# A four-stage SSM and MoE kernel on one Trainium2 core: 120 waits at the head of ScalarE's program, softmax and mixing diagonals between the first expert tiles

## The chip, the cores and the metric

One core of one Trainium2 chip. The metric is device time of one execution in microseconds (us); the kernel before took 726.38, 729.1 and 730.08 us in three runs, median 729.1.

## The reference

Four stages on x of 2048 tokens (four sequences of 512) by D = 256, fp32, each as residual and layernorm around a layer:

```python
    x = x + _layernorm(_L0_attn_ref(_layernorm(x), ...))   # selective scan, 16 states
    x = x + _layernorm(_L0_ffn_ref(_layernorm(x), ...))    # signs of activations times signs of centred weights
    x = x + _layernorm(_L1_attn_ref(_layernorm(x), ...))   # selective scan, 16 states
    x = x + _layernorm(_L1_ffn_ref(_layernorm(x), ...))    # mixture of experts
```

The last one is what the change is about:

```python
        scores = jax.nn.softmax(t @ gate_w.T, axis=-1)
        weights, indices = jax.lax.top_k(scores, TOP_K)          # 2 of 16 experts
        y = jnp.zeros_like(t)
        for e in range(N_EXPERTS):
            w_e = jnp.sum(jnp.where(indices == e, weights, 0.0), axis=-1)
            y = y + _swiglu(t, w1[e], w3[e], w2[e]) * w_e[:, None]
        z = _swiglu(t, sw1, sw3, sw2)                            # two shared experts, 352 wide together
        return (y + z).reshape(shape)
```

## The kernel before

The tokens are worked in 16 chunks of 128 (C), in four groups (Q) of four. Each engine has a program of its own, written out by hand and held together with semaphores: nothing schedules it, and the order of the source is the order on the engine. SP starts the plain DMAs, POOL (GpSimd) the indirect ones. In the setup, DVE (VectorE) and ACT (ScalarE) normalise x in turns: statistics, square root (`stage("std")`, ACT L760), reciprocal, scale. Two scans of some 175 us each follow with a short feed-forward stage between them, then gate logits and top-2.

The mixture has three parts. (1) `shared(0, 14)` on TensorE (PE), ACT and DVE: the shared experts for 14 of the chunks. A chunk is eight `up` matmuls in two groups g (L1220), on ACT a silu for each g (L920), on DVE a gate for each g (L617), three transposes (L1270), ACT's two copies of them into gatedT (L927, L928), six matmuls into ysum (L1277 to L1279) and ACT's copy into f_moe (L935). A chunk is spread over three steps, so that each step holds the `up` of chunk c, the transposes of c - 1 and the ysum of c - 2. Beside it DVE works out where each row goes, and POOL scatters the 2048 rows twice, 32 indirect DMAs (L1009), into x_sorted, ordered by expert; it starts when `slots_ready` comes, and is held back by `gated_ready`, 11 scatters to four chunks. (2) 47 tiles of 128 rows, each of one expert: SP loads a tile (L334, ring of LOADS = 4), PE transposes it (L1318), DVE copies it (`tile_in`, L701), PE does four `up` matmuls (L1220), ACT a silu (L948), DVE the gate (`tile_gate`, L705), PE two transposes (`turn`, L1224 and L1225), ACT two copies (`turned_out`, L942 and L943), PE four `down` matmuls (`tile_down`, L1228 and L1229), DVE the copy out (`tile_out`, L712), POOL the indirect store to y_tok (L1015). (3) `shared(14, 16)` for the last two chunks, then the mixing: for each chunk the shared part (L1284) and the two routed rows of each token, multiplied on PE by diagonal matrices that hold the gate weights (`routed_part`, L1292), the final norm and the store.

`run_tiles` is the same on each engine: six steps (LOADS + 2) written out, a loop of nine rounds of four tiles, and the rest written out. A step on DVE is

```python
                if i >= 0:
                    tile_gate(at, i)
                if i + 2 < TILES:
                    tile_in(at, i + 2)
                if i >= 1:
                    tile_out(at, i - 1)
                if at.m is None and 0 <= i < Q:
                    restore(i)
                elif at.m is None and i == Q:
                    softmax()
```

`restore` adds the mean back to the residual, four chunks at a time (L730). `softmax()` prepares the gate values on DVE (L402 to L406), `stage("softmax")` is the exp on ACT (L844), which needs another activation table than silu, so a table load stands ahead of it and behind it; `softmax_sums()` divides by the sums (L412 to L416). In before, exp stands behind the last tile, the sums behind that, and `mix_weights(q)` on ACT (L911) makes the 32 diagonals (128 x 128 each) in the tail, the first eight between silus of chunk 14, the other 24 behind chunk 15; they lie over the weights w2a in `arena`, so they wait for `ty_ready` of all tiles.

Of the kernel before, what the change touches and what calls it, by code (L numbers as in the profile page):

```python
# [11 lines left out]
P = 128  # L12
# [4 lines left out]
C = T // P  # L17
# [20 lines left out]
ZERO_TILES = 2  # L38
SHARED_CHUNKS, ROW_STORES = 4, 11


def sandwich_kernel(nc, x, eye, a_log, d_skip, w_in, w_dt, b_dt, gamma, beta, weight, bias, alpha,
# [3 lines left out]
    with ctx:  # L46
# [84 lines left out]
        inv_p = [(inv_p0[0], slice(0, C // 2)), (inv_p0[1], slice(C // 2, C)), (inv_p1, slice(0, C))]  # L131
        slot_part = sb("slot_part", [P, 2, C], U32)
# [39 lines left out]
        mix_diag = arena[:, 0:2 * C * P].rearrange("p (k c d) -> p k c d", k=2, c=C)  # L172
# [67 lines left out]
        combine = [("softmax", 0), ("gates", 1), ("gates", 2), ("m_stat", 0), ("m_norm", 0), ("m_stat", 1), ("m_norm", 1),  # L240
# [109 lines left out]
        def _(dve):  # L350
# [345 lines left out]
            token_rows()  # L696

# [16 lines left out]
            def tile_step(at, i):  # L714
                if i >= 0:
                    tile_gate(at, i)
                if i + 2 < TILES:
                    tile_in(at, i + 2)
                if i >= 1:
                    tile_out(at, i - 1)  # L720
                if at.m is None and 0 <= i < Q:
                    restore(i)
                elif at.m is None and i == Q:
                    softmax()
# [10 lines left out]
            for name, q in combine:  # L735
                if name == "softmax":
                    softmax_sums()
                elif name == "gates":
                    shared_gates(2 * (SHARED_FIRST + q) - shared_done[0])
                elif name == "m_stat":  # L740
                    dve.wait_ge(mixed, q + 1)
                    stat(None, q, mixing=True)
                elif name == "m_norm":
                    scale(name, q)
                else:
                    for c in range(q * CQ, (q + 1) * CQ, 2):
                        dve.wait_ge(m_normed, c + 2)
                        dve.tensor_tensor(X[:, c:c + 2, :], X[:, c:c + 2, :], f_moe[:, c:c + 2, :], ALU.add).then_inc(out_ready, 1)
# [3 lines left out]
        def _(act):  # L752
# [139 lines left out]

            for name, q in in_turn(into_ssm, range(Q)):
                stage(name, q, 0)
# [9 lines left out]
            def mix_weights(q):  # L904

                if q == 0:
                    act.wait_ge(weights_ready, 1)
                    act.wait_ge(ty_ready, TILES)
                for c in range(q * CQ, (q + 1) * CQ):
                    for k in range(2):  # L910
                        ins = act.activation(mix_diag[:, k, c, :], ident[:, :], ACT.Copy, scale=weights[:, c, k:k + 1])  # L911
                ins.then_inc(mix_ready, 1)

            def shared(lo, hi):
                for c in range(lo, hi + 2):
# [6 lines left out]
                    if hi == C and c == lo:  # L922
                        mix_weights(0)
# [7 lines left out]
                    if c - 2 >= lo:  # L931
                        if c == SHARED_FIRST + 1:
                            tile_step(Tile(), -1)
                        act.wait_ge(moe_ready, c - 1)
                        act.activation(f_moe[:, c - 2, :], ysum[c % 2][:, 0:D], ACT.Copy).then_inc(moe_copied, 1)  # L935
                    if lo == 0:
                        for r in range(CQ + 2 * c, min(CQ + 2 * c + 2, C)):
                            row_norm(r)
# [6 lines left out]
            def tile_step(at, i):  # L945
                if 0 <= i + 1 < TILES:
                    act.wait_ge(tup_ready, at(i + 2))
                    act.activation(silu[:, (i + 1) % 2, :], bank[(i + 1) % 2][:, 0:INTER], ACT.Silu).then_inc(tsilu_ready, 1)  # L948
                if i >= 0:
                    act.wait_ge(tgT_ready, at(i + 1))  # L950
                    turned_out(i % 2).then_inc(tgT_copied, 1)

# [3 lines left out]
            stage("softmax", 0, 2)  # L956
            shared(SHARED_FIRST, C)
            for q in range(1, Q):
                mix_weights(q)
# [60 lines left out]
        def _(pe):  # L1020
# [226 lines left out]
            def shared(lo, hi):  # L1247

                for c in range(lo, hi + 2):
                    if c >= hi and lo == 0:  # L1250
                        tiles_begin(c)
                    if c == INVERSE_AT + 1 and lo == 0:
                        inverse()
# [18 lines left out]
                    if c - 2 >= lo:  # L1272
                        k = c % 2
                        pe.wait_ge(gT_copied, c - 1)
                        if c >= 4:
                            pe.wait_ge(moe_copied, c - 3)
                        pe.matmul(ysum[k][:, 0:D], gatedT[:, k, 0, :], w2a[:, E, :], start=True, stop=False)  # L1277
# [8 lines left out]
            def routed_part(q):  # L1286

                pe.wait_ge(mix_ready, q + 1)
                pe.wait_ge(y_loaded[q], 16 * 2)
                for k in range(2):  # L1290
                    for c in range(q * CQ, (q + 1) * CQ):
                        ins = pe.matmul(mix(c), mix_diag[:, k, c, :], y_k[k][:, c, :], start=False, stop=k == 1,  # L1292
                                        skip_group_check=True)
                ins.then_inc(mixed, 1)
# [48 lines left out]
            tile_down(Tile(), TILES - 1)  # L1343
            pe.wait_ge(ty_copied, TILES)
# [38 lines left out]
def run_tiles(engine, step, begin=-2):  # L1383

    first = LOADS + 2
# [50 lines left out]
```

## Time and profile before

| what | value |
|---|---|
| three runs | 726.38, 729.1, 730.08 us |
| the profiled execution: its own time | 730.28 us |
| its span in the profile | 728.5 us |
| mean granted clock of TensorE | 0.941 |
| setup | 0 to about 55 us |
| scan 0, feed-forward, scan 1 | 55 to about 485 us |
| gate, routing, 14 shared chunks | 485 to 573 us |
| 47 tiles | 573 to 689.5 us |
| two shared chunks, mixing, norm, store | 689.5 to 728.5 us |

In the page's rows, PE is TensorE's matmul, PEld its weight load, DVE VectorE, ACT ScalarE, POOL GpSimd, SP the engine that starts plain DMAs. L with a number is a line of the kernel before; `out<-in` names tiles, where `bank` is PSUM, and `rings`, `arena` and `w_sb` are SBUF areas that several tiles share. In the chain of waits a row is a start, a length and what the end of the program waited for there; a "q" behind an engine's name is its sequencer, working off instructions that aren't counted as busy.

### The profile page before, as it was taken

What the parts mean: (1) busy time and instruction counts of PE and PEld (TensorE: products, weight loads), DVE (VectorE), ACT (ScalarE), POOL (GpSimd) and SP (SyncE); (2) the same over time, 40 slices, a digit from 0 to 9 for tenths busy, and PEclk for the clock granted to TensorE, in tenths of its full rate; (3) what the DMA queues carried; (4) which work ended last, traced back from release to release, by engine and by line L of the source; (5) the groups of instructions that cost most, each with busy time, mean ns of one, the idle gap of its engine ahead of it and who ended that gap; (6) DMA issues with size and microseconds to landing.
All of it is one profiled execution on the core that took longest, in us unless ns stands there. A gap on an engine that the chain in (4) does not pass through costs nothing.

```text
span 728.5 us, 13123 instructions
## 1 busy us (share of the span) xinstructions
PE 646.7 (89%) x4406; PEld 551.9 (76%) x4409; DVE 544.3 (75%) x1030; ACT 527.1 (72%) x1295; POOL 443.5 (61%) x396
## 2 busy tenths in 40 slices
PE   4758999999994669399999999989969999999995
PEld 2348999999993424399999999986747667777684
DVE  6797999999997895789999999977712543443316
ACT  2959999999996969599999999864523222222374
POOL 0036999999996340379999999971753133333400
PEclk9957999999997869589999999999998999999999
DMA  6022444455440000225544444480222233333173
GB/s 181 5 73 76 147 143 138 141 138 149 132 139 1 0 2 18 57 90 148 148 140 148 139 150 141 119 247 13 94 81 79 66 97 106 108 103 106 58 239 115
DMA packets 57579, 77.85 MB, mean 107 GB/s; under 512 B 8113, under 2 KB 38481, under 8 KB 57521
## 3 DMA queue, kind: packets, MB, share of 16 engines
q1 hardware_dynamic: 53728, 66.75, 30.8%
q0 software_dynamic: 3792, 10.36, 4.0%
q8 instruction: 32, 0.52, 0.3%
q14 instruction: 27, 0.21, 0.1%
HBM read 58.21 MB, written 18.87 MB: 106 GB/s over the span
## 4 chain that ended last, share of the span: by engine, by line
PE 77%; DVE 10%; ACT 9%; issue 1%; another core or an unknown queue 1%; POOL 1%; DMA 1%; ACTq 0%; DVEq 0%
PE bank L1152 24%; PE bank L1175 15%; PE bank L1220 12%; PE bank L1154 4%; ACT tok_a L770 3%; PE bank L1228 3%; PE bank L1229 3%; PE bank L1065 2%; PE bank L1171 2%; DVE st L371 2%; DVE arena L469 1%; PE bank L1318 1%; PE bank L1279 1%; PE bank L1277 1%
## 5 line engine op out<-in xcount | busy, mean ns | idle before, releaser
L975 POOL TENSOR_TENSOR arena<-arena,rings 128x512 f32<-128x512 f32 x256 | 317.3, 1282 | 23.2 <-DVE arena L572 22.3
L572 DVE TENSOR_TENSOR_SCAN arena<-rings,bank 128x512 f32<-128x512 f32 x256 | 302.2, 1210 | 14.1 <-PE bank L1154 12.5
L1152 PE MATMUL bank<-rings,tok_a 128*128 128x128 f32 x1536 | 218.0, 279 | 4.7 <-ACT rings L867 4.7
L1152 PEld LDWEIGHTS bank<-rings,tok_a 128*128 128x128 f32 x1536 | 196.5, 196 | 5.5 <-issue 5.5
L877 ACT ACTIVATE rings<-arena,a_sb 128x512 f32<-128x512 f32 x256 | 170.0, 711 | 1.2 <-DVE arena L572 1.0
L1175 PE MATMUL bank<-ident,arena 128*128 128x128 f32 x1024 | 152.4, 273 | 1.1 <-POOL arena L975 1.1
L867 ACT ACTIVATE rings<-ident,b_tok 128x128 f32<-128x128 f32 x384 | 124.8, 390 | 0.4 <-ACT tok_a L832 0.4
L1175 PEld LDWEIGHTS bank<-ident,arena 128*128 128x128 f32 x1024 | 119.4, 141 | 1.9 <-POOL arena L975 1.9
L1015 POOL DMA_INDIRECT y_tok<-rings,dest x47 | 45.4, 967 | 89.6 <-DVE rings L712 89.3
L948 ACT ACTIVATE silu<-bank 128x176 f32<-128x176 f32 x47 | 14.9, 317 | 84.2 <-PE bank L1220 84.2
L1154 PE MATMUL bank<-ident,rings 128*128 128x128 f32 x256 | 70.7, 276 | 0.0
L712 DVE COPY rings<-bank 128x256 f32<-128x256 f32 x47 | 20.0, 425 | 67.4 <-PE bank L1229 67.4
L867 ACT ACTIVATE rings<-tok_a,b_tok 128x256 f32<-128x256 f32 x128 | 63.6, 497 | 0.0
L1220 PE MATMUL bank<-w_sb,rings 128*128 x188 | 63.6, 461 | 0.0
L990 POOL TENSOR_TENSOR arena<-arena,feat_a 128x512 f32<-128x512 f32 x8 | 13.2, 1644 | 74.2 <-DVE arena L469 74.2
L1009 POOL DMA_INDIRECT x_sorted<-tok_a,slot_u x32 | 33.0, 1033 | 35.9 <-DVE slot_u L650 19.9
L1220 PE MATMUL bank<-w_sb,feat_a 128*128 128x352 f32 x128 | 43.8, 485 | 8.0 <-DVE gated L617 7.0
L1220 PEld LDWEIGHTS bank<-w_sb,feat_a 128*128 128x128 f32 x128 | 24.7, 198 | 22.0 <-DVE gated L617 8.4
L617 DVE SCALAR_TENSOR_TENSOR gated<-bank,x_scale,silu 128x176 f32<-128x176 f32 x32 | 12.3, 398 | 38.0 <-ACT silu L920 20.9
L1220 PEld LDWEIGHTS bank<-w_sb,rings 128*128 128x128 f32 x188 | 32.1, 190 | 10.2
L1154 PEld LDWEIGHTS bank<-ident,rings 128*128 128x128 f32 x256 | 37.1, 145 | 0.0
L920 ACT ACTIVATE silu<-bank,x_scale 128x176 f32<-128x176 f32 x32 | 12.9, 407 | 33.1 <-PE bank L1220 22.0
(174 smaller groups left out, 941.4 us busy)
## 6 DMA issues: line engine op xcount, KB each, us to landing
rings<-c_rows SPq DMA_DIRECT2D x128, 256.0 KB, 3.4
w_sb<-w SPq DMA_DIRECT2D x18, 352.0 KB, 4.2
x_sorted<-zeros SPq DMA_DIRECT2D x47, 128.0 KB, 3.3
rings<-x_sorted SPq DMA_DIRECT2D x47, 128.0 KB
arena<-w SPq DMA_DIRECT2D x2, 2048.0 KB, 12.6
residual<-x SPq DMA_DIRECT2D x4, 512.0 KB, 5.6
tok_a<-y_tok SPq DMA_DIRECT2D x4, 512.0 KB, 7.4
w_sb<-y_tok SPq DMA_DIRECT2D x4, 512.0 KB, 8.5
```

Of the source, the lines that this page charges most:

```text
L572: dve.tensor_tensor_scan(state[:, u % STATE_RING, :], abar[:, u % ABAR_RING, :], bank[u % B_RING][:, :], 0.0, ALU.mult, ALU.add).then_inc( ...
L770: act.activation(dst[:, c, :], y, ACT.Identity, scale=rstd[:, c:c + 1], bias=shift[:, c:c + 1])\
L867: ins = act.activation(dst, src, ACT.Copy, scale=b_tok[:, c, n:n + 1])
L877: act.activation(abar[:, u % ABAR_RING, :], dtT[:, h, b * SEQ:(b + 1) * SEQ], ACT.Exp, scale=a_sb[l][:, h, n:n + 1]).then_inc(abar_ready, 1)
L975: pool.tensor_tensor(s, s, crep[:, k % CREP_RING, :], ALU.mult).then_inc(hc_ready, 1)
L1009: pool.indirect_dma_start(out=x_sorted, out_offset=bass.IndirectOffsetOnAxis(ap=slot_u[k][:, c:c + 1], axis=0), in_=tok_a[:, c, :], in_off ...
L1015: pool.indirect_dma_start(out=y_tok, out_offset=bass.IndirectOffsetOnAxis(ap=dest[:, i:i + 1], axis=0), in_=tile_y[:, i % LOADS, :], in_of ...
L1152: pe.matmul(o, tok_a[:, c, h * P:(h + 1) * P], v_ring[:, s % V_RING, j, 0:P], start=True, stop=True)
L1154: ins = pe.transpose(o, v_ring[:, s % V_RING, j, h * P:(h + 1) * P], ident[:, :])
L1175: ins = pe.matmul(y_part(b, j, h), state[:, u % STATE_RING, j * P:(j + 1) * P], ident[:, :], start=False, stop=n == N - 1, is_transpose=Tr ...
L1220: ins = pe.matmul(bank[k][:, 0:2 * INTER], xT[h], w13_sb[:, h, e, :], start=h == 0, stop=h == H - 1)
L1228: pe.matmul(ysum[o][:, 0:D], gatedT[:, k, 0, :], w2a[:, e, :], start=first, stop=False)
```

## The change

- ACT's program begins with 120 waits on the semaphore of the first x load (PROGRAM_SHIFT), ahead of everything else.
- `softmax()` on DVE moves from tile 4 to behind `token_rows()`, ahead of the gates of chunks 12 and 13; exp on ACT moves from behind the tiles to behind the f_moe copy of step c = 13 of `shared(0, 14)`, with a table load ahead of it and the load of silu's table behind it; `softmax_sums()` moves from the tail to tile 0.
- `restore` moves by one tile to i = 1 to 4, and ahead of `tile_out`.
- The 32 diagonals move to other memory (rings and route) and into ACT's tile steps 2 to 12, three to a step.
- `tile_down` of the last tile moves to behind the `up` matmuls of chunk 14, and PE's wait for all tile copies to ahead of that chunk's ysum.
- 14 tile steps are written out (UNROLLED = LOADS + 10), and the loop has seven rounds.

```diff
@@ constants
+PROGRAM_SHIFT = 120
+UNROLLED = LOADS + 10
@@ memory
+        mix_diag = [rings[:, inv_at + n * P:inv_at + (n + 1) * P] if n < 12 else route[:, (n - 12) * P:(n - 11) * P]
+                    for n in range(2 * C)]
-        mix_diag = arena[:, 0:2 * C * P].rearrange("p (k c d) -> p k c d", k=2, c=C)
-        combine = [("softmax", 0), ("gates", 1), ...
+        combine = [("gates", 1), ...
@@ DVE
             token_rows()
+            softmax()
...
                     tile_in(at, i + 2)
+                if at.m is None and i == 0:
+                    softmax_sums()
+                elif at.m is None and 1 <= i <= Q:
+                    restore(i - 1)
                 if i >= 1:
                     tile_out(at, i - 1)
-                if at.m is None and 0 <= i < Q:
-                    restore(i)
-                elif at.m is None and i == Q:
-                    softmax()
...
             for name, q in combine:
-                if name == "softmax":
-                    softmax_sums()
-                elif name == "gates":
+                if name == "gates":
@@ ACT
+            for _ in range(PROGRAM_SHIFT):
+                act.wait_ge(ld_x[0], 16)
             for name, q in in_turn(into_ssm, range(Q)):
                 stage(name, q, 0)
...
-            def mix_weights(q):
-                if q == 0:
+            def mix_weights(first):
+                if first == 0:
                     act.wait_ge(weights_ready, 1)
-                    act.wait_ge(ty_ready, TILES)
-                for c in range(q * CQ, (q + 1) * CQ):
-                    for k in range(2):
-                        ins = act.activation(mix_diag[:, k, c, :], ident[:, :], ACT.Copy, scale=weights[:, c, k:k + 1])
-                ins.then_inc(mix_ready, 1)
+                    act.wait_ge(inverse_ready, 1)
+                for n in range(first, min(first + 3, 2 * C)):
+                    ins = act.activation(mix_diag[n], ident[:, :], ACT.Copy, scale=weights[:, n // 2, n % 2:n % 2 + 1])
+                    if n % (2 * CQ) == 2 * CQ - 1:
+                        ins.then_inc(mix_ready, 1)
...
-                    if hi == C and c == lo:
-                        mix_weights(0)
...
                         act.activation(f_moe[:, c - 2, :], ysum[c % 2][:, 0:D], ACT.Copy).then_inc(moe_copied, 1)
+                        if c == SHARED_FIRST - 1:
+                            stage("softmax", 0, 2)
+                            act.preload_act_table_set("silu_and_others")
...
                     turned_out(i % 2).then_inc(tgT_copied, 1)
+                if at.m is None and 2 <= i < UNROLLED:
+                    mix_weights(3 * (i - 2))
...
             run_tiles(act, tile_step, 0)
-            stage("softmax", 0, 2)
             shared(SHARED_FIRST, C)
-            for q in range(1, Q):
-                mix_weights(q)
@@ PE
+                    if hi == C and c == lo:
+                        tile_down(Tile(), TILES - 1)
...
+                        if hi == C and c - 2 == lo:
+                            pe.wait_ge(ty_copied, TILES)
...
             run_tiles(pe, tile_step, 0)
-            tile_down(Tile(), TILES - 1)
-            pe.wait_ge(ty_copied, TILES)
             shared(SHARED_FIRST, C)
@@ run_tiles
-    first = LOADS + 2
+    first = UNROLLED
```

The new code's lines are a few numbers further on (ACT's square root L760 becomes L762, exp L844 L846, `restore` L730 L734, `tile_out` L712 L716). Three places show how the instructions now stand. The first is the head of ACT's program, with the semaphores that each instruction waits for; instructions that only wait aren't listed. Before:

```order
L760 ACT_TABLE_LOAD
L760 ACTIVATE std<-mom,eps_sb 128x4 [waits var_ready] x2
L792 ACTIVATE feat_a<-bank 128x512 [waits tr_ready] x2
L760 ACTIVATE std<-mom,eps_sb 128x4 [waits var_ready]
L796 ACTIVATE rings<-bank 96x512 [waits proj_ready]
```

And with the change:

```order
L762 ACT_TABLE_LOAD [waits ld_x0,var_ready]
L762 ACTIVATE std<-mom,eps_sb 128x4 [waits ld_x0]
L762 ACTIVATE std<-mom,eps_sb 128x4 [waits var_ready]
L794 ACTIVATE feat_a<-bank 128x512 [waits tr_ready] x2
L762 ACTIVATE std<-mom,eps_sb 128x4 [waits var_ready]
L798 ACTIVATE rings<-bank 96x512 [waits proj_ready]
```

The table load of the square root, which waited for nothing, now waits for x and for the variance. Two waits share one instruction, so that 120 are 60 instructions and the last stands on the first activation.

The second place is DVE's program from the gates of chunks 12 and 13 (`gated<-bank,x_scale,silu`) into the first tiles. Before:

```order
L692 TENSOR_TENSOR dest<-inv_sb,spare_sb 128x47
L617 SCALAR_TENSOR_TENSOR gated<-bank,x_scale,silu 128x176 x4
L701 COPY rings<-bank 128x256 x2
L705 TENSOR_TENSOR gated<-silu,bank 128x176
L701 COPY rings<-bank 128x256
L730 TENSOR_SCALAR residual<-residual,mean_in 128x256 x4
L705 TENSOR_TENSOR gated<-silu,bank 128x176
L701 COPY rings<-bank 128x256
L712 COPY rings<-bank 128x256
L730 TENSOR_SCALAR residual<-residual,mean_in 128x256 x4
L705 TENSOR_TENSOR gated<-silu,bank 128x176
```

With the change (after row L620):

```order
L705 COPY rings<-bank 128x256 x2
L709 TENSOR_TENSOR gated<-silu,bank 128x176
L705 COPY rings<-bank 128x256
L415 TENSOR_REDUCE row<-gates 128x16
L417 RECIPROCAL row<-row 128x16
L419 TENSOR_TENSOR gates<-gates,row 128x16x2
L709 TENSOR_TENSOR gated<-silu,bank 128x176
L705 COPY rings<-bank 128x256
L734 TENSOR_SCALAR residual<-residual,mean_in 128x256 x4
L716 COPY rings<-bank 128x256
L709 TENSOR_TENSOR gated<-silu,bank 128x176
```

The four restore instructions stood behind the copy out (L712) and ahead of the next gate; now they stand ahead of the copy out (L716).

The third place is ACT's program from the last shared steps into the first tiles. Before:

```order
L935 ACTIVATE rings<-bank 128x256 [waits moe_ready]
L927 ACTIVATE gatedT<-bank 128x256 [waits gT_ready]
L928 ACTIVATE gatedT<-bank 96x128
L935 ACTIVATE rings<-bank 128x256 [waits moe_ready]
L948 ACTIVATE silu<-bank 128x176 [waits tup_ready]
```

With the change:

```order
L937 ACTIVATE rings<-bank 128x256 [waits moe_ready]
L846 ACT_TABLE_LOAD
L846 ACTIVATE gates<-gates 128x288 [waits sm_in]
L940 ACT_TABLE_LOAD
L929 ACTIVATE gatedT<-bank 128x256 [waits gT_ready]
L930 ACTIVATE gatedT<-bank 96x128
L937 ACTIVATE rings<-bank 128x256 [waits moe_ready]
L953 ACTIVATE silu<-bank 128x176 [waits tup_ready]
```

Between the copy of f_moe and the copies into gatedT there are now a table load, exp and a second table load.

## Rows read from the trace of the kernel before

**Rows 1.** The page, busy time of each engine, share of the span, instructions (x).

```profile
PE 646.7 (89%) x4406; PEld 551.9 (76%) x4409; DVE 544.3 (75%) x1030; ACT 527.1 (72%) x1295; POOL 443.5 (61%) x396
```

**Rows 2.** The chain of waits in the shared chunks: start, length, what.

```profile
526.30 2.37 PE bank L1220 x8
...
530.30 2.88 PE bank L1220 x8
...
544.82 5.06 PE bank L1220 x8
```

**Rows 3.** Timeline, ACT, 526 to 552: start, length; in brackets idle before, releaser.

```profile
531.08 0.38 ACT L935 ACTIVATE rings<-bank 128x256 f32<-128x256 f32 x1 [1.50 <-issue]
...
537.46 0.41 ACT L920 ACTIVATE silu<-bank,x_scale 128x176 f32<-128x176 f32 x1 [3.84 <-remote]
```

**Rows 4.** Windows: stretch, length, busy PE, PEld, DVE, ACT, POOL, clock, DMA, GB/s.

```profile
544.80:551.90 7.10, 7.08 (x18) 4.75 (x19) 1.07 (x3) 1.88 (x7) 3.75 (x4) 0.58 0.15 55
```

**Rows 5.** The page, DMA queue and kind: packets, MB, share of 16 engines.

```profile
q14 instruction: 27, 0.21, 0.1%
```

**Rows 6.** The DMA view of the stretch 525 to 526, same columns.

```profile
q14 instruction: 1, 0.01, 2.0%
```

**Rows 7.** The timeline, POOL's row scatters, the first and the last of 32.

```profile
507.45 1.14 POOL L1009 DMA_INDIRECT x_sorted<-tok_a,slot_u  x1 [19.95 <-DVE slot_u L650]
...
555.54 0.95 POOL L1009 DMA_INDIRECT x_sorted<-tok_a,slot_u  x1 [1.02 <-DVE gated L617]
```

**Rows 8.** Chain of waits, in the setup and ahead of scan 0.

```profile
0.74 3.91 DMA residual<-x
...
6.52 0.31 ACT std L760
...
55.50 0.04 ACTq L884
...
55.57 0.04 ACTq L885
```

**Rows 9.** The timeline, ACT, in the setup.

```profile
0.73 1.28 ACT L760 ACT_TABLE_LOAD   x1 [0.73 <-PEq L1425]
```

**Rows 10.** The windows, last shared chunks and ten looped tiles, columns as above.

```profile
556.50:575.30 18.80, 18.80 (x104) 14.15 (x101) 6.81 (x23) 6.25 (x21) 0.00 (x0) 1.00 0.21 64
592.00:616.90 24.90, 24.90 (x122) 18.52 (x121) 10.19 (x30) 6.49 (x30) 9.54 (x10) 1.00 0.32 104
```

**Rows 11.** Timeline: copy of chunk 11 (ACT), PE behind it, exp in its place.

```profile
565.50 0.38 ACT L935 ACTIVATE rings<-bank 128x256 f32<-128x256 f32 x1 [0.75 <-PE bank L1279]
...
568.55 0.59 PE L1277 MATMUL bank<-arena,gatedT 128*128 128x256 f32 x2
...
688.11 1.28 ACT L844 ACT_TABLE_LOAD   x1
689.40 0.44 ACT L844 ACTIVATE gates<-gates 128x288 f32<-128x288 f32 x1
```

**Rows 12.** The chain of waits, first tiles.

```profile
573.26 0.43 PE bank L1228 x2
...
574.59 1.05 DVE residual L730 x4
...
585.80 0.43 PE bank L1228 x2
...
588.57 0.43 PE bank L1228 x2
...
591.06 0.43 PE bank L1228 x2
```

**Rows 13.** The timeline, PE, ACT and DVE behind the last tile.

```profile
690.06 2.63 PE L1220 MATMUL bank<-w_sb,feat_a 128*128 128x352 f32 x8 [0.59 <-DVE rings L712]
...
702.91 7.10 ACT L911 ACTIVATE arena<-ident,gates 128x128 f32<-128x128 f32 x24
...
713.00 1.43 DVE L371 BATCH_NORM_STATS2 st<-bank 128x6 f32<-128x256 f32 x4 [2.39 <-PE bank L1292]
```

More of the change, by code:

```diff
@@ L238, in sandwich_kernel @@
                 ("gate", 3), ("pick", 2), ("x_norm", 0)]
-        combine = [("softmax", 0), ("gates", 1), ("gates", 2), ("m_stat", 0), ("m_norm", 0), ("m_stat", 1), ("m_norm", 1),
+        combine = [("gates", 1), ("gates", 2), ("m_stat", 0), ("m_norm", 0), ("m_stat", 1), ("m_norm", 1),
                    ("m_out", 0), ("m_stat", 2), ("m_norm", 2), ("m_out", 1), ("m_stat", 3), ("m_norm", 3), ("m_out", 2),
@@ L1291, in routed_part @@
                     for c in range(q * CQ, (q + 1) * CQ):
-                        ins = pe.matmul(mix(c), mix_diag[:, k, c, :], y_k[k][:, c, :], start=False, stop=k == 1,
+                        ins = pe.matmul(mix(c), mix_diag[2 * c + k], y_k[k][:, c, :], start=False, stop=k == 1,
                                         skip_group_check=True)
```

## The prediction

> **What bounds the kernel now.** I read the page first. TensorE is busy for 89% of the span, the other engines for 61 to 75% [rows 1], so the chain of waits goes through TensorE nearly everywhere, and an edit on ScalarE (ACT) or VectorE (DVE) counts only where TensorE waits for it. I therefore went along the chain and looked for stretches in which it leaves TensorE's steady pace. There are four that the change touches: the setup, one hole in the shared chunks, the first routed tiles, and the seam behind the last tile.
>
> The hole is the largest. Shared chunks follow one another every 4.00 us: the eight `up` matmuls start at 526.30 and at 530.30 [rows 2]. The chunk after the next, due at 538.30, starts at 544.82 [rows 2]: 6.5 us lost. TensorE isn't slow there, it has nothing to do. ACT is late: its copy at 531.08 is the first late one, and the silu at 537.46 stands idle for 3.84 us, put down to "remote", though its matmuls began at 530.30 and take some 2.5 us [rows 2, 3]. When TensorE goes on it runs at a granted clock of 0.58, a mix of its 1.2 and 2.4 GHz levels, and the next chunk takes 7.1 instead of 4.0 us [rows 4]: 3.1 us more. Together the hole costs 9.6 us.
>
> What makes ACT late? The DMA view shows one packet of an "instruction" queue, q14, between 525 and 526 [rows 6], and that queue has only 27 in the whole run [rows 5]. The copy at 531.08 is ACT's sixth activation behind that packet. Meanwhile POOL sends its row scatters, from 507.45 to 555.54 [rows 7]. My reading is that ACT goes on to a freshly fetched block of its program there, that the delivery of the block is slow while the scatters fill the DMA queues, and that ACT gets its instructions a few at a time. The view doesn't name the engine whose block it was, so this is an inference. I do have one point against it: the same could be seen if TensorE's signals reached ACT late.
>
> **The change part by part.**
>
> *1. The 120 waits.* As built they are 60 wait-only instructions, and the first table load now stands behind them (the order shows it). x lands at 0.74 + 3.91 = 4.65 [rows 8]. A wait-only instruction of ACT takes 0.04 us, and two in a row start 0.07 apart (55.50, 55.57) [rows 8]; I take 0.055, so 60 of them end at 4.65 + 3.3 = 7.95. Then the table load, 1.28 us, which ran at 0.73 before [rows 9], gives 9.23, where the first square root started at 6.52 [rows 8]. So +2.7 us. Bounds: the load begins with the variance at 6.50, +1.3; 0.07 each, 4.65 + 4.2 + 1.28 = 10.13, +3.6. The setup is a chain of DVE and ACT in turns, so I carry all of it to the end.
>
> *2. The same waits move ACT's program against its blocks.* DVE, ACT and POOL have 2721 timed instructions [rows 1], and with SP they share 27 packets [rows 5]: about 100 timed instructions, with their waits some 120 an estimate, to a packet. So 60 is half a block. The block that began behind 525.5 now begins 60 ACT instructions earlier. From 507.45 to 525.5 there are four and a half chunks, each with five activations and two waits on ACT, the early ones with two norm rows too: some 40 instructions, so the new start lies before the first scatter; the next one lies half a block later, beyond 555.54, among the first tiles. If my reading of the hole holds, ACT crosses no block while scatters run, and the hole goes: -9.6 us, at least -6.5 should the clock fall all the same. At the other end nothing is gained.
> Against that stands a rule. The Trainium skill, in "Runtime: NRT & Kernel Launch", section Instruction fetch mechanics, says that an engine's program is fetched ahead in order, and that the cost of a block is mostly hidden behind the issue of instructions. By it the shift would gain nothing, and the time would be that of rival A. The page gives blocks of 16 KiB; this trace shows 27 packets of 0.21 MB together, about 8 KB each [rows 5]. That the hole begins six activations behind such a packet speaks against the rule here, but doesn't settle it.
>
> *3. softmax() on DVE ahead of two chunks' gates.* Three instructions. In 556.5 to 575.3 DVE is busy for 6.81 of 18.80 us while PE is busy throughout [rows 10]. They fit beside it: 0.
>
> *4. exp and two table loads on ACT behind chunk 11's copy.* In the old place the load takes 1.28, exp 0.44 and the load back the same 1.28 [rows 11]: 3.0 us. In the new place the copy starts at 565.50 and takes 0.38, so ACT is free at 568.9. Its next two copies, one about as long as that one and the other shorter, partly overlapped, end near 569.5; TensorE went on behind them at 568.55 [rows 11]. So +0.9 us; at the low end 0, if the tiles' own matmuls stand in. What is removed in the tail lay under the last tile's work: 0.
> The Trainium skill, "ScalarE: Activation LUTs", section What ACT_TABLE_LOAD costs, adds a drain of 1.38 us to every switch. Here exp starts at 689.40 behind a load that began at 688.11 and took 1.28, so no drain is seen [rows 11]; by the page the sum would be 2.8 us higher.
>
> *5. restore and the rest ahead of the wait for tile_out.* The first routed tiles are late: from 573.26 to 585.80 four of them take 12.54 us, where a steady one takes 2.49 (588.57 to 591.06) [rows 12]. The chain passes through DVE's four restore instructions, 1.05 us, between a tile_out copy and the next gate [rows 12]. In steady tiles DVE is busy for 10.19 of 24.90 us over ten tiles, so idle for 1.47 in each [rows 10]; ahead of the wait, 1.05 fits. Gain 12.54 - 4 x 2.49 = 2.6 us. Lower bound: only the softmax tile's share, 0.65. The step at the loop's entry (585.80 to 588.57, 2.77) [rows 12] stays, eight tiles later.
>
> *6. 32 diagonals in tiles 2 to 12.* One takes 7.10 / 24 = 0.30 us [rows 13], three per tile 0.9. ACT is busy for 6.49 of 24.90 over ten tiles [rows 10], 1.84 idle per tile: 0. In the tail they ran to 710.0, and the statistics behind them still waited 2.39 us for TensorE at 713.00 [rows 13]. So taking them out gains 0 too.
>
> *7. tile_down(46) and the wait for the last copy.* The matmuls of shared chunk 14 started at 690.06 after 0.59 us idle for the copy of the last tile [rows 13]. Now they start once the previous down is out. With the signal's way the idle time and some issue go: -0.75 us, at least -0.59. The y loads depend on the last store, which moves with the tiles.
>
> *8. Fourteen unrolled tiles, seven rounds instead of nine.* TensorE is busy for all of 24.90 us over ten looped tiles [rows 10]; unrolled ones have the same instructions. 0.
>
> Sum without part 2: 2.7 + 0.9 - 2.6 - 0.75 = +0.3 us, with bounds of about -2 and +3.9. With part 2: 0.3 - 9.6 = -9.3. The profiled execution took 730.28 (span 728.5 and 1.8 around it), 1.2 above the median of 729.1. So 721.0 for it, and **719.8** as a median.
>
> **The rivals.**
>
> *Rival A: the hole stays.* The signals from TensorE, or the scatters themselves, make ACT late, and where its program stands doesn't matter. For it: the idle time is put down to "remote", not to issue [rows 3], and TensorE's and POOL's programs stand as before up to that place. Against it: nothing else in 507.45 to 530 was late although the scatters ran all along. The time is the sum without part 2: 729.4.
>
> *Rival B, slower: the hole moves into the tiles and lasts.* The cause is a new block under indirect transfers, as I say, but the next block now begins among the first tiles, and from there POOL stores y rows for each tile (busy 9.54 of 24.90 us [rows 10]). Before, from 531.08 to 544.82 [rows 2, 3], six waits of ACT took 13.7 us, 2.3 each. If the two waits of ACT in each of five tiles came late by as much, that would be 4.6 us a tile, of which the 1.84 idle covers its part: 2.8 x 5 = 14 us. It decides from the point where a tile's lateness exceeds 1.84 us. Time 719.8 + 14 = 733.8; a mild form ends between that and 719.8. Against it: the stores leave gaps in which a block can arrive.
>
> *Rival C: the loop lies across a block's end.* Each of seven rounds would fetch two blocks. Priced like a wait in the hole, 2.3 us less DVE's idle 1.47, that is 7 x 2 x 0.8 = 11.6 us more: 731.4, or 741 with the hole still there. Against it: the nine rounds before ran at TensorE's own pace [rows 10], and of few places only one is bad.
>
> **How the numbers follow.** 0.5% is 3.65 us, about what a measurement of this kernel can tell from no change: faster is below 725.45, slower above 732.75. Chances: hole gone 0.52 (its own range 717 to 725, from the bounds of the other parts and the runs' spread), A 0.27 (727 to 733), B 0.11 (723 to 735), C 0.06, others, such as a second hole elsewhere, 0.04. Faster: 0.50 of the first, 0.03 of B, 0.01 of A: 0.54. Slower: 0.03 of A, 0.05 of B, 0.03 of C, 0.03 of others: 0.14. The rest, 0.32, is the same. The range reaches from below the first case into A's upper half: 716 to 732, which leaves out about 0.2.
>
> **What would show it.** In the profile after, the first square root should start near 9.2 (below 7.8 or above 10.1: part 1 is mis-sized). Shared chunks should come every 4.0 us throughout, with a granted clock of 1.00: if the hole stands where it was, part 2 is wrong and A right. Behind exp TensorE should wait about 0.9 us. The first tiles should be 2.49 us apart; if one among them is late by several us with ACT idle on "remote", it is B; if looped tiles exceed 2.49, it is C. Shared chunk 14 should follow the last down without a gap. The forecast is wrong as a whole if the hole is gone and the time still isn't below 725.

## The result and the profile after

Over 42 runs of each the changed kernel takes 730.39 us and the kernel before 728.88; the ratio is 1.0023, 95% interval 1.0014 to 1.0032. It is slower by 1.7 us (1.0 to 2.3). The forecast was 719.8; rival A, by which the hole stays, gave 729.4. The profiled execution of the changed kernel took 729.85 us, its span is 727.7.

The chain of waits in the shared chunks of the changed kernel, to be held against [rows 2]:

```profile
532.38 2.37 PE bank L1224 x8
...
540.75 4.39 another core or an unknown queue
...
546.79 5.06 PE bank L1224 x8
```

Here the chunk behind the one at 536.4 was due at 540.4 and started at 546.79: 6.4 us lost where it was 6.5 [rows 2], and two microseconds later on the clock, as everything is. The windows show the slow clock behind it as in [rows 4]:

```profile
546.80:553.80 7.00, 7.00 (x18) 4.69 (x19) 1.05 (x3) 1.86 (x7) 3.66 (x4) 0.58 0.16 56
```

ACT's timeline: the late start in the setup, the wait in the hole that answers to [rows 3], and exp with its two loads at the new place.

```profile
9.09 1.28 ACT L762 ACT_TABLE_LOAD   x1 [9.09 <-issue]
10.39 0.30 ACT L762 ACTIVATE std<-mom,eps_sb 128x4 f32<-128x4 f32 x1
...
545.15 0.38 ACT L937 ACTIVATE rings<-bank 128x256 f32<-128x256 f32 x1 [4.41 <-remote]
...
567.42 0.38 ACT L937 ACTIVATE rings<-bank 128x256 f32<-128x256 f32 x1 [0.75 <-PE bank L1287]
567.82 1.28 ACT L846 ACT_TABLE_LOAD   x1
569.11 0.44 ACT L846 ACTIVATE gates<-gates 128x288 f32<-128x288 f32 x1
569.58 1.28 ACT L940 ACT_TABLE_LOAD   x1
```

The first square root stands at 10.39 instead of 6.52 [rows 8]. TensorE's timeline behind exp, and behind the last tile:

```profile
571.47 0.70 PE L1285 MATMUL bank<-arena,gatedT 128*128 128x256 f32 x2 [0.83 <-ACT gatedT L930]
...
689.03 0.59 PE L1233 MATMUL bank<-arena,gatedT 128*128 x2
689.46 2.53 PE L1224 MATMUL bank<-w_sb,feat_a 128*128 128x352 f32 x8
```

It waits 0.83 us behind exp, and chunk 14 follows the last down without the idle time of [rows 13]. The first tiles in the chain, which answer to [rows 12]:

```profile
576.28 0.43 PE bank L1232 x2
578.77 0.43 PE bank L1232 x2
581.25 0.43 PE bank L1232 x2
583.74 0.43 PE bank L1232 x2
586.23 0.43 PE bank L1232 x2
```

They are 2.49 us apart from the first on, with the diagonals beside them. So the small parts went as worked out, and the two larger ones, the hole and the waits, did not.

### The profile page after: what moved, and what is told of

It reads as the page before. It is cut to its first block, busy times and chain, and to the rows that moved or that the text cites. A ratio compares the mean times of both kernels' runs of the same rounds, so it can differ in the third digit from the quotient of the medians.

```text
span 727.7 us, 13120 instructions
## 1 busy us (share of the span) xinstructions
PE 644.4 (89%) x4406; PEld 552.0 (76%) x4409; DVE 544.0 (75%) x1030; ACT 526.6 (72%) x1295; POOL 443.2 (61%) x396
## 4 chain that ended last, share of the span: by engine, by line
PE 75%; DVE 11%; ACT 10%; issue 2%; POOL 1%; another core or an unknown queue 1%; DMA 1%; ACTq 0%; DVEq 0%
PE bank L1156 24%; PE bank L1179 15%; PE bank L1224 13%; PE bank L1158 4%; ACT tok_a L772 3%; PE bank L1232 3%; PE bank L1233 3%; DVE st L374 2%; PE bank L1175 2%; DVE tok_a L442 2%; DVE arena L472 1%; PE bank L1326 1%; PE bank L1300 1%; PE bank L1292 1%; PE bank L1095 1%
## 5 line engine op out<-in xcount | busy, mean ns | idle before, releaser
L716 DVE COPY rings<-bank 128x256 f32<-128x256 f32 x47 | 20.0, 425 | 63.5 <-PE bank L1233 63.5
L620 DVE SCALAR_TENSOR_TENSOR gated<-bank,x_scale,silu 128x176 f32<-128x176 f32 x32 | 12.3, 398 | 36.8 <-ACT silu L924 28.7
```

## The experiments

Three theories of the hole were left. P: a block of TensorE's program, since one packet of q8, the second queue of instruction packets, stands at the hole's beginning in both kernels (530.75, 532.79). G: a block of POOL's. N: the number of scatters. In the runs without ScalarE's waits ("the changed kernel without the waits") PROGRAM_SHIFT is 0.

**e1: the change without its 120 waits**

```diff
-PROGRAM_SHIFT = 120
+PROGRAM_SHIFT = 0
```

> The changed kernel without its 120 waits on ScalarE, all else as changed. In its profile the first square root stood at 10.39 us, 3.87 later than before, and the shared chunks 2.1 us later. Every theory of the hole at 533 to 546 expects this kernel to have the first square root back at 6.5 and the shared chunks 2.0 us earlier, so 728.3 us or less against 730.4 with the waits. If where ScalarE's program stands has a part in the hole, its length changes from the 6.6 us that it had with the waits and without them; if not, the hole lies behind the same chunk with the same 6.5 us.

Measured: 724.36 us, ratio to before 0.9952 (0.9938 to 0.9966). This is the change's gain without the waits: 3.5 us. The hole is behind the same chunk: ACT's longest wait there is 5.04 us, and the next chunk starts at 544.43 (due 538.15). With ScalarE's program in another place the hole did not move along or go, so part 2 of the prediction is wrong.

**e2: TensorE's program moved (before, 240 waits at its head)**

```diff
         def _(pe):
+            for _ in range(240):
+                pe.wait_ge(gT_cleared, 1)
```

> The kernel before with 240 waits (120 instructions) at the head of TensorE's program, on an event that is over by 2 us, so that they end about when TensorE's first work comes. Theory P (TensorE's program): the hole begins within half a microsecond of a packet of the instruction queue q8, at 530.75 before and at 532.79 in the changed kernel; 120 instructions are three chunks, so both move 12 us earlier, to about 518. Theory G (POOL's program): a q14 packet at 525.50 and 527.23 was POOL's, and POOL goes on to a new block at about 531; nothing moves, and the hole stays at 531. Theory N (number of scatters): the hole begins at the 19th scatter in a row whatever the programs; it stays at 531. Time: P 725 to 735, by how many scatters are allowed then; G and N 729.

Measured: 731.69 us, 1.0058 (1.0040 to 1.0076); its own waits delay the first scan by 3.3 us. The DMA view of 520 to 522, then ACT's timeline:

```profile
q8 instruction: 1, 0.02, 4.8%
```

```profile
534.38 0.41 ACT L920 ACTIVATE silu<-bank,x_scale 128x176 f32<-128x176 f32 x1 [1.55 <-PE bank L1222]
...
542.82 0.38 ACT L935 ACTIVATE rings<-bank 128x256 f32<-128x256 f32 x1 [4.37 <-remote]
```

The packet moved to 520.9 and the hole did not follow it. P falls.

**e3 and e4: POOL's program moved (before; the change without the waits)**

```diff
             pool.memset(gatedT[:, :, :, :], 0.0).then_inc(gT_cleared, 1)
+            for _ in range(120):
+                pool.wait_ge(ld_x[0], 16)
```

> The kernel before with 120 waits (60 instructions) in POOL's program ahead of its first work, where POOL is idle until 39 us, so they cost nothing themselves. Theory G: POOL's 32 scatters are some 70 instructions, so that 60 instructions put the new block ahead of the first scatter; the hole goes, 729 - 9.6 = 719 us. Theories P and N: the hole stays at 531 with 6.5 us, 729 us.

> The changed kernel without the waits on ScalarE, and with 120 waits in POOL's idle time instead. Theory G: 9.6 us less than without both, about 718.5. Theories P and N: the same as the changed kernel without the waits on ScalarE, about 728.

Measured: e3 727.97 us, 1.0001 (0.9990 to 1.0012); e4 725.60, 0.9969 (0.9958 to 0.9981). The holes stand where they stood, with ACT's waits of 5.05 and 5.74 us. G falls. With e1 and e2, neither ACT's nor TensorE's nor POOL's program makes the hole by its place. DVE's program wasn't moved; it stays where it is in e9, e12 and e13 too, in which the hole moves or goes.

**e5 and e6: fewer scatters**

```diff
-                for c in range(C):
+                for c in range(0 if k else 8, C):       # e5
-            for k in range(2):
+            for k in range(1):                          # e6
```

with SP's wait lowered to 24 and 16 scatters.

> The changed kernel without the waits on ScalarE, and without the first 8 of POOL's 32 row scatters: the rows of eight chunks' first choices aren't put in place. The scatters still begin at 507.5 and come 1.27 us apart. Theory N (the hole comes with the 19th scatter in a row, so with their number or the time since the first): it begins again about 24 us behind the first scatter, at 531, or later where the shared chunks hold the scatters back. Theory K (it comes with the second round of scatters, which has no norms to wait for): the second round begins 8 scatters earlier, at about 517.5, and the hole with it, at 518 to 521. If it depends on neither but on TensorE's chunk, 531.

> The changed kernel without the waits on ScalarE, and without the second round of 16 scatters: the rows of every token's second choice aren't put in place, the zeros that are there are worked on instead. All theories that tie the hole to the scatters expect no hole: shared chunks every 4.0 us and a clock of 1.00 up to the tiles, 6.3 us of waiting and 1.6 us of slow clock less than the 724.4 with it, about 716. If the hole stands in the profile alone and not in undisturbed executions, the median stays at 724.

Measured: e6 717.59 us, 0.9840 (0.9803 to 0.9877); TensorE is busy in the hole's whole place:

```profile
506.00:546.00 40.00, 39.51 (x167) 28.70 (x168) 21.48 (x45) 19.44 (x58) 17.72 (x16) 1.00 0.19 66
```

So the hole belongs to the scatters, and it costs time in the median of the runs and not only in the profiled one: without it the time falls by 1.1% more than in e1, 8 us. One copy of ACT, at 531.70, is 0.7 us late; by then the 16 scatters were over.

In e5 (one execution, 720.31 us) ACT is late twice, the first time at 528.97, behind the 12th scatter:

```profile
528.97 0.38 ACT L937 ACTIVATE rings<-bank 128x256 f32<-128x256 f32 x1 [1.41 <-PE bank L1287]
...
532.55 0.41 ACT L924 ACTIVATE silu<-bank,x_scale 128x176 f32<-128x176 f32 x1 [1.74 <-remote]
```

Six signals of TensorE come 0.5 to 2.3 us late there. POOL, held back by the gates, pauses from 531.5 to 533.7, and from 534.93 ACT is prompt again; TensorE has lost 0.2 us. The second time begins at 543.71, behind the 22nd scatter, and the next chunk starts 2.4 us late (548.14; the same two chunks are 5.4 us apart in e6, for other matmuls lie between them). Theory N expected 24 us and about 19 scatters, and the first time came after 19 us and 12. The second round of scatters began at 524.23 in this run. The first late signal was due 4.1 us behind that, where it was due 0.3 us behind it in the kernel before; by this run alone K isn't excluded.

**e7: at most four scatters in flight**

```diff
+                    if k * C + c >= 4:
+                        pool.wait_ge(sorted_n[(k * C + c) % 4], 16 * ((k * C + c) // 4))
```

(each of four semaphores counts every fourth scatter).

> The changed kernel without the waits on ScalarE, in which a scatter is issued only when the one four before it has landed. Theory N as a backlog (each scatter takes longer than the 1.27 us from one to the next, and what piles up by the 19th stops TensorE's signals): no hole, 716 to 719 us, if the scatters still end by 550. Theory N as a plain count, and K: the hole stays, 724. If the limit slows the scatters to over 1.6 us each, their end moves to 560 and the first tile waits for its rows instead: 724 to 728.

Measured: 724.17 us, 0.9940 (0.9920 to 0.9960), as e1. The limit never held a scatter back, they come 1.26 us apart as before: each had landed by the time four more were due. So it isn't the data of the scatters that piles up. The hole's end can be read here; ACT, then POOL:

```profile
536.82 0.41 ACT L926 ACTIVATE silu<-bank,x_scale 128x176 f32<-128x176 f32 x1 [3.81 <-remote]
537.56 0.38 ACT L931 ACTIVATE gatedT<-bank 128x256 f32<-128x256 f32 x1 [0.33 <-remote]
...
538.00 0.38 ACT L939 ACTIVATE rings<-bank 128x256 f32<-128x256 f32 x1
538.26 0.41 ACT L926 ACTIVATE silu<-bank,x_scale 128x176 f32<-128x176 f32 x1
```

```profile
534.32 0.96 POOL L1017 DMA_INDIRECT x_sorted<-tok_a,slot_u  x1 [0.30 <-issue]
538.42 0.96 POOL L1017 DMA_INDIRECT x_sorted<-tok_a,slot_u  x1 [3.14 <-DVE gated L622]
```

POOL pauses from 535.3 to 538.4, since the late gates hold it back, and ACT then catches up.

**e8: the waits at no cost of their own**

```diff
+            act.preload_act_table_set("sqrt_and_others")
             for _ in range(PROGRAM_SHIFT):
-                act.wait_ge(ld_x[0], 16)
+                act.wait_ge(gT_cleared, 1)
```

> The changed kernel, its 120 waits behind the first table load, and on an event that is over by 1.7 us instead of x: ScalarE's program stands as far from its start as in the changed kernel, but the waits end at about 6.7 instead of 9.1 and the table load no longer follows them. If the waits cost only their own time, 3.87 us at the first square root, this kernel takes as long as the one without them, 724.4. If it is the place of ScalarE's program that makes the changed kernel slower, it stays at 730. The waits' time accounts for 2.1 us at the shared chunks in the profile, the medians differ by 6.0; half way, 726 to 728, would be both.

Measured: 726.49 us, 0.9968 (0.9949 to 0.9986), the first square root at 6.75. The interval overlaps that of e1 and not that of the change: the waits cost by their time. A cost of the place isn't shown, nor is one of a microsecond or two excluded.

**e9: one pause**

```diff
+                    if (k, c) == (0, 14):
+                        pool.wait_ge(gated_ready, 16)
```

> The changed kernel without the waits on ScalarE, in which the 15th scatter also waits for the gates of shared chunk 7, so that POOL pauses once for about 3.6 us at 526 to 530. Theory M (something that scatters in a row fill faster than it empties is full after 16 or 17 of them; then TensorE's signals come late until the scatters pause; seen so far: onset with the 17th in a row, and with the 23rd where there had been pauses): the pause empties it, the 17 scatters behind it end at 551, and the hole is gone or shrinks to its last 1 to 2 us: 716 to 719. Theory N as a plain count: the hole comes behind the 17th scatter, so at 533 to 534 and as long as before: 724 to 727.

Measured: 726.02 us, 0.9968 (0.9956 to 0.9981). The beginning moved, as M says: ACT is first late at 538.38, behind the 21st scatter. But it then lasted until the scatters ended:

```profile
538.38 0.38 ACT L937 ACTIVATE rings<-bank 128x256 f32<-128x256 f32 x1 [1.21 <-PE bank L1289]
...
552.45 0.38 ACT L937 ACTIVATE rings<-bank 128x256 f32<-128x256 f32 x1 [5.76 <-remote]
```

By then enough gates were done for POOL to go on to the 31st scatter at 550.12. The expected time was wrong: a pause shifts the hole, and it lasted here until POOL had issued all the scatters that the gates allowed.

**e10: more waits in POOL's program between scatters**

```diff
+                    for _ in range(6 if k or c else 0):
+                        pool.wait_ge(slots_ready, 1)
```

> The changed kernel without the waits on ScalarE, with three more wait-only instructions of POOL ahead of each scatter, so that they come some 1.45 instead of 1.27 us apart and end at about 552.5. Theory M: filling is slower, the hole begins later and is shorter, or doesn't come: 716 to 720. Theory N: the hole comes with the 17th scatter, at 531, and lasts as before: 724 to 727. If TensorE's signals pass only between two scatters, more room between them is enough: no hole.

Measured: 726.08 us, 0.9975 (0.9959 to 0.9991). The scatters still came 1.26 us apart, since the waits lay beside a scatter's own time; the hole stayed. For the pace it is inconclusive. It does exclude K: ACT is first late at 529.18, and the second round begins at 529.73.

**e11: restore behind tile_out again**

```diff
-                elif at.m is None and 1 <= i <= Q:
-                    restore(i - 1)
                 if i >= 1:
                     tile_out(at, i - 1)
+                if at.m is None and 1 <= i <= Q:
+                    restore(i - 1)
```

> The changed kernel without the waits on ScalarE, with restore behind tile_out again, in tiles 1 to 4. By the prediction's part 5, restore there makes each of four tiles some 0.65 us late: 2.6 us, so 727.0 against 724.4 without this edit. If the gain in the tiles came from elsewhere (exp and its tables ahead of them), no difference: 724.4.

Measured: 727.91 us, 1.0002 (0.9989 to 1.0015), 0.5% above e1. Its chain has restore back in it, and the tiles 3.1 us apart:

```profile
575.22 0.47 PE bank L1232 x2
...
576.59 1.05 DVE residual L734 x4
...
578.38 0.43 PE bank L1232 x2
```

That is part 5 of the prediction.

**e12 and e13: scatters spaced by a memset**

```diff
+                    if k or c:
+                        if k * C + c > 1:
+                            pool.wait_ge(paced, k * C + c - 1)
+                        pool.memset(pace[:, :], 0.0).then_inc(paced, 1)
```

with `pace` 128 x 640 in e12 and 128 x 256 in e13, base e1.

> The changed kernel without the waits on ScalarE, with a memset of 128 x 640 on POOL ahead of each scatter but the first, so that the scatters come some 1.9 us apart and end at about 567. Theory M, worked out from the onsets so far (17 scatters in a row by 530 in the changed kernel without waits; 21 with one pause of 2.8 us; 23 with pauses of 5.9 us together): a scatter takes some 1.9 us to be worked off, and the hole begins when they are 10 us ahead of that. At 1.9 us apart: no hole, shared chunks 4.0 us apart up to the tiles; the tiles then wait for their rows, so the time is between 722 and 728. If the hole comes in spite of that, M is wrong.

> The same with a memset of 128 x 256, so that the scatters come some 1.55 us apart and end at 556. Theory M: 10 us of lead are reached only behind 28 scatters, so at most a short hole at the end; rows arrive at about 561 where the tiles could start on them at 556: 719 to 723, a few us under the 724.4 without this edit. By a plain count of 17 the hole comes at 534: 726 or more.

Measured: e12 732.62 us, 1.0087 (1.0072 to 1.0101), above the expected 722 to 728; e13 722.10, 0.9936 (0.9922 to 0.9950). In e12 the scatters come 1.78 us apart. TensorE runs on without a gap, then waits for its rows; a windows row and TensorE's timeline:

```profile
506.00:550.00 44.00, 43.55 (x213) 31.99 (x212) 23.32 (x49) 20.65 (x61) 40.17 (x45) 1.00 0.19 66
```

```profile
570.44 0.66 PE L1331 MATMUL bank<-ident,rings 128*128 128x128 f32 x2 [15.86 <-DMA rings<-x_sorted]
```

All 32 scatters and no hole. In e13 (1.46 us apart) ACT is first late at 550.68, by some 1.3 us and behind the 28th scatter, and the wait for rows is short:

```profile
550.68 0.41 ACT L925 ACTIVATE silu<-bank,x_scale 128x176 f32<-128x176 f32 x1 [3.58 <-PE bank L1229]
```

```profile
560.34 0.41 PE L1331 MATMUL bank<-ident,rings 128*128 128x128 f32 x2 [3.21 <-DMA rings<-x_sorted]
```

A count of 17 falls, and the lateness came at the scatter that M had named, the 28th. e13 leaves nothing out and beats both kernels: the one before by 0.64%, the changed one, by their two ratios to before, by 0.9% (6.3 us). Against e1, from which it differs by the memsets alone, it is 0.16% faster (1.2 us), and the two intervals overlap: a gain by the spacing isn't shown.

**e14: the waits alone, on the kernel before**

```diff
+            for _ in range(120):
+                act.wait_ge(ld_x[0], 16)
             for name, q in in_turn(into_ssm, range(Q)):
```

> The kernel before with the 120 waits on ScalarE and nothing else of the change. By the profiles the first square root comes 3.87 us later and the shared chunks 2.1 us later: 2 to 4 us, ratio 1.003 to 1.0055. By the medians of the changed kernel with its waits and without them (1.0023 and 0.9952) the waits cost 5.2 us: 1.007. Where the waits help against something (a shorter hole), less than 1.003.

Measured: 730.92 us, 1.0069 (1.0054 to 1.0084): 5.0 us (3.9 to 6.1), the larger of the two expectations.

**The onsets together.** ACT's first late instruction, and the scatters issued by then. The last column is 1.89 us for each, less the time since the first; 1.89 is an estimate, fitted to the onsets of before, e5 (the second one) and e9, and e13 is a test of it.

| kernel | first scatter | first late | scatters | time since the first | lead |
|---|---|---|---|---|---|
| before | 507.45 | 531.08 | 17 | 23.6 | 8.5 |
| after | 509.53 | 533.12 | 17 | 23.6 | 8.5 |
| e1 | 507.47 | 532.29 | 18 | 24.8 | 9.2 |
| e2 | 509.56 | 534.38 | 18 | 24.8 | 9.2 |
| e5 | 509.73 | 528.97 | 12 | 19.2 | 3.4 |
| e5, second time | 509.73 | 543.71 | 22 | 34.0 | 7.6 |
| e7 | 505.42 | 530.47 | 18 | 25.1 | 9.0 |
| e9 | 507.05 | 538.38 | 21 | 31.3 | 8.4 |
| e13 | 507.85 | 550.68 | 28 | 42.8 | 10.1 |
| e12 | 506.19 | none | 32 | | |

The beginning varies between 12 and 28 scatters and 19 and 43 us. The lead is 8.4 to 10.1 us in all but e5; e3, e4, e8, e10, e11 and e14, which aren't listed, begin behind 16 to 19 scatters with 8.2 to 9.7. In e5 a lead of 3.4 was enough, and the one late copy of e6 has 6.7. So the estimate fits what a pause and a slower pace did (e9, e12, e13) and not e5; a rule isn't shown.

There is one more rival: TensorE's own place. In before, the changed kernel, e5, e6, e7 and e8 the first late signal is the same one of its program, the ysum of step c = 6, and in e1 to e4 and e14 it is the one behind it. That place isn't enough: in e9, e12 and e13 this signal is prompt, and the hole comes 8 us later, never, and 19 us later. Whether it has a part where the scatters are dense stays open.

## Why the prediction was wrong

**Part 2 failed**, "ACT crosses no block while scatters run, and the hole goes: -9.6 us". It was worth 0. ACT was late there because TensorE's signals reached it late, the point that the prediction itself held against its reading and gave to rival A. In the kernel before, a row each of TensorE's timeline, the chain and ACT's timeline show it for one signal, that of the transposes:

```profile
532.50 0.49 PE L1270 MATMUL bank<-ident,gated 128*128 128x128 f32 x3
...
537.87 1.72 another core or an unknown queue
...
539.61 0.38 ACT L927 ACTIVATE gatedT<-bank 128x256 f32<-128x256 f32 x1 [1.74 <-remote]
```

The transposes end at 532.99. ACT, free since 537.87, waits until 539.59 and copies them at 539.61. The trace also records when the semaphores count up: this one at 539.59, 6.6 us behind the matmul that counts it up. So it is the signal that comes late, and not ACT that answers late. By ACT's starts, the five signals from 530.30 on come 0.7, 1.7, 4.7, 6.6 and 8.1 us late, while those of ACT and DVE that the trace records from 530 to 546 come 0.01 us behind the end of their instructions.

The packet at 525.5, six activations ahead of the first late one, wasn't even ACT's. In the three kernels with the 120 waits on ACT (changed, e8, e14) the q14 packet beside that chunk is still there, 1.0 us ahead of the chunk's `up` as in e1 (527.2, 524.8 and 527.6). Another one, at 534.4 in before and 533.3 in e1, is gone from its place, and there is one at 502.7, 500.4 and 503.1 instead, ahead of the first scatter. The DMA view of 502 to 504 in the changed kernel, where e1 has no such packet:

```profile
q14 instruction: 1, 0.01, 1.2%
```

So a block of ACT's did move ahead of the scatters, as part 2 had worked out, and the hole stayed behind the 17th or 18th scatter, as it did with the other programs moved (e2 to e4). The rule of the Trainium skill in "Runtime: NRT & Kernel Launch", section Instruction fetch mechanics, by which fetching the program is mostly hidden, would have given 729.4, and I had weighed one packet's place in time more than it. These runs agree with it as far as they can tell: no run shows a cost of a program's place beside that of the waits. What was missing is a second row: one packet near one hole could not tell the engines apart, and "remote" as the releaser already pointed to a late signal.

**Part 1 was mis-sized.** The prediction had 2.7 us, bounds 1.3 to 3.6. A wait-only instruction with nothing to wait for takes 0.077 us: the chain of the changed kernel shows each as 0.04 on ACT's sequencer and 0.04 of issue.

```profile
4.58 0.04 ACTq L896
4.62 0.04 issue
4.66 0.04 ACTq L896
4.69 0.04 issue
```

The prediction had taken 0.055 for it and 0.07 as the upper bound. The table load followed all of them, at 9.09, and the square root came 3.87 us later, outside the bounds. In the profiles the first scan starts at 61.86 (changed) and 61.84 (e14), and at 57.8 to 59.2 in the kernels without these waits or e2's: 2.6 to 4.1 us later. The medians say 5.0 (3.9 to 6.1). Why somewhat more than the profiles show stays open.

**The others held.** Part 4: 0.9 forecast, 0.83 idle. Part 5: 2.6 forecast; four tiles take 9.95 instead of 12.54 us, and e11 gives it back. Part 6: the tiles with diagonals stay at 2.49. Part 7: from the last down's start to chunk 14's, 1.18 us became 0.43, so -0.75. Parts 3 and 8 show no cost. Together -2.45 was forecast for all but the waits and the hole; e1 measured -3.5 (-4.5 to -2.5), at its edge. With the waits' 5.0, that gives +1.5, and 1.7 was measured. The 10.6 us between 719.8 and 730.4 are 9.6 for the hole and 2.3 for the waits, less 1.05 for the other parts and 0.2 by which the median of before was lower. One sum of the prediction was wrong: with its own bounds the upper end without part 2 is 3.6 + 0.9 - 0.65 - 0.59 = 3.3 and not 3.9; nothing else hangs on it.

**The rivals.** A was right in the cause it named, late signals, and within 1 us of the time. The second is luck in part: its sum had 2.3 us too little for the waits and 1.05 too little gain for the other parts, and the two errors nearly cancel. B and C didn't come: TensorE is busy for all of the 24.90 us from 600.0, as in [rows 10], and no early tile is late.

## What to carry to other kernels

A wait at the head of an engine's program costs time where the setup is a chain of turns (120 of them on ACT: 3.87 us at the first square root, 5.0 in the median of e14), and nothing that shows where the engine is idle (e3: the same waits on POOL, ratio 1.0001). It also holds back what would have run before it, such as a table load. Before a stall is put down to an engine's own program, one should see whose signal comes late, and move two candidates by different amounts: the place that the stall keeps narrows its cause. A burst of indirect transfers may cost more in another engine's signals than in its own time. Spacing it too far makes the work behind it wait for its last rows (e12); a small spacing (e13) took the hole nearly away, but what was left of the gain against e1, 1.2 us, isn't clear of noise.

## What the runs showed of the hardware that was not expected

POOL's row scatters, 1.26 us apart, leave TensorE's signals alone until some 16 to 19 of them are issued (12 in e5) and then delay them. The first comes 0.4 to 2.2 us late, and the worst in a full hole 6.6 to 10.8. Those that are still out then come within 0.25 us of one another, 1.7 to 3.0 us behind the end of the last scatter ahead of a pause of POOL (before, changed, e1, e5, e7, e9). TensorE's own matmuls go on, and the signals of ACT and DVE are prompt meanwhile: in the kernel before a silu ends at 537.87, DVE's gate starts at 537.90 and ends at 538.30, and TensorE's next matmul starts at 538.36. At 1.46 us apart four signals are late, behind the 28th scatter, by 1.3 to 1.5 us; at 1.78 us apart it doesn't come at all. It behaves like something that is worked off at some 1.9 us a scatter (an estimate from the onsets) and is full when the scatters are 8 to 10 us ahead, but e5 does not fit that. What fills is not settled: it isn't the rows' landing (e7) and isn't the place of ACT's, TensorE's or POOL's program (e1 to e4).
